# A recurrent state stored by image, 128-column transposes, and another order of loads and stores in the last stage

**Profiler page.** One profiled execution on the slowest core, in us unless ns is written; L12 is line 12 of the kernel. 1 busy time (PEld: TensorE's weight loads), 2 busy tenths in 40 slices (PEclk: granted clock), 3 DMA queues, 4 the chain that ended last, 5 costly groups with the idle time before them and its releaser, 6 DMA issues. The chain is left out here.

```text
span 1312.3 us, 13008 instructions; the slowest of 8 cores (1283.9 to 1312.3 us)
## 1 busy us (share of the span) xinstructions
PE 1056.4 (80%) x4616; PEld 677.6 (52%) x4616; DVE 963.5 (73%) x1261; ACT 804.4 (61%) x911; POOL 420.7 (32%) x355
## 2 busy tenths in 40 slices
PE   3845048989899898998989989615797889989997
PEld 3845035555565555655556555302343334449896
DVE  2667949999999999999999999814455546743432
ACT  1757835667666666666666676311555556678785
POOL 0255741322313223131231312103333344428454
PEclk9877568999999999999999999867899899999999
DMA  6779890223352233522335322059999997737768
GB/s 165 253 223 298 284 317 25 89 82 107 103 172 88 78 110 104 171 90 74 114 104 165 96 69 87 32 155 228 223 226 230 230 218 193 197 103 256 228 200 285
DMA packets 125166, 212.37 MB, mean 162 GB/s; under 512 B 3844, under 2 KB 97054, under 8 KB 117150
## 3 DMA queue, kind: packets, MB, share of 16 engines
q1 hardware_dynamic: 125102, 211.55, 56.8%
HBM read 139.44 MB, written 72.09 MB: 161 GB/s over the span
## 5 line engine op out<-in xcount | busy, mean ns | idle before, releaser
L1020 PE MATMUL pC<-xn,tp 112*128 112x512 f32 x512 | 238.6, 625 | 30.3 <-DMA tp<-in_taps 30.3
L834 POOL TENSOR_TENSOR tmp<-fi 128x512 f32<-128x512 f32 x32 | 40.7, 1271 | 497.1 <-DVE n L812 467.4
L1020 PEld LDWEIGHTS pC<-xn,tp 112*128 112x128 f32 x512 | 100.1, 199 | 157.7 <-issue 114.0
L1205 POOL TENSOR_SCALAR xn<-xg,rstd_x,nmr_x 112x1024 f32<-112x1024 f32 (+1 forms) x128 | 106.4, 850 | 220.2 <-PE pC L1020 112.2
L622 PE MATMUL pZ<-n,nident 128*128 128x512 f32 x192 | 97.4, 617 | 59.3 <-DVE n L811 57.0
L1064 ACT ACTIVATE zt<-pC 64x512 f32<-64x512 f32 x128 | 75.6, 591 | 105.7 <-PE pC L1020 95.8
L711 ACT ACTIVATE tmp<-tmp 128x512 f32<-128x512 f32 x128 | 77.1, 626 | 98.9 <-POOL tmp L837 97.9
L593 PE MATMUL pZ<-first,xnT 128*128 128x256 f32 x512 | 134.9, 387 | 0.0
L1305 ACT ACTIVATE hT<-dT,bias_o,scale_o 64x512 f32<-64x512 f32 x128 | 100.0, 781 | 31.4 <-PE dT L1278 29.6
L1174 DVE TENSOR_TENSOR hs<-zt,pC 64x512 f32<-64x512 f32 x128 | 87.7, 685 | 40.4 <-ACT zt L1064 36.5
L593 PEld LDWEIGHTS pZ<-first,xnT 128*128 128x128 f32 x512 | 99.7, 195 | 19.8 <-issue 0.6
(11 more groups left out here) (149 smaller groups left out, 2300.8 us busy)
## 6 DMA issues: line engine op xcount, KB each, us to landing
xg<-x SPq DMA_DIRECT2D x32, 896.0 KB, 12.8
tabs<-tabs SPq DMA_DIRECT2D x8, 2560.0 KB, 15.0
stage<-tabs SPq DMA_DIRECT2D x16, 1280.0 KB, 9.4
stage<-in_x SPq DMA_DIRECT2D x8, 2048.0 KB, 12.6
stage<-in_x SPq DMA_DIRECT2D x16, 1024.0 KB, 11.4
x<-ot SPq DMA_DIRECT2D x8, 2048.0 KB
xs<-x SPq DMA_DIRECT2D x32, 512.0 KB, 9.2
x1t<-x1n SPq DMA_DIRECT2D x16, 1024.0 KB, 6.6
```

What stands on the lines that cost most here:

```text
L1020: last = pe.matmul(pC[c % NPS][:, :], tp[g % NTP][:, cc, dist, :], xn[g % 2][:, cc, :, :, dist:dist + K], start=dist == 0, stop=dist == 1)
L1205: p.tensor_scalar(view(dst[:, 0, 0, b, to:to + 1], [B * (K + 1), BLK], [BLK * B * (K + 1), CG], [1, k1 - k0]), src[:, :, b, :, k0:k1], rst ...
```

**Old kernel.**

| | before |
|---|---|
| median of 3 runs (lowest to highest) | 1315.21 us (1301.91 to 1318.76) |
| the profiled execution's own time | 1314.67 us |
| its span, slowest core | 1312.3 us |
| spans of the 8 cores | 1283.9 to 1312.3 us |
| PE / DVE / ACT / POOL busy over the span | 80 / 73 / 61 / 32% |
| median landing of a load / a store of the last stage | 6.6 / 8.6 us |

**Reference program.**

```python
gate_A = sigmoid(conv7x7(x, gate_A_kernel))       # circular, per channel
gate_B = sigmoid(conv7x7(x, gate_B_kernel))
b_t = conv7x7(x, B_kernel) * gate_B
a_t = a_spatial * gate_A                          # zero outside a 7x7 patch at the corners
log_z, log_coeffs = -softplus(-a_t), -softplus(a_t)
log_values = log_z + log(softplus(b_t) + 1e-6)
h_final = exp(scan over T = 8 steps of h = exp(log_coeffs) * h + exp(log_values))
return h_final @ W_out + b_out                    # and x + this is the layer's output
```

**Modification.**

`hs` changes from 64 pairs x 512 columns to 128 channels x 256 columns, with image 0 on partitions 0 to 63 and image 1 on 64 to 127. The gate is always in the upper half of the bank and the convolution in the lower. PSUM is taken as three buffers of two banks, for two channels. ScalarE and VectorE work on one image of two channels at a time, once both channels are there. In the last stage a tile has eight rows of both images. A turn is four transposes of 128 x 128, its eviction one activation on 128 partitions. A load and a store are two DMAs of 64 partitions each. There are five buffers; for tile t the queue issues the store of t and then the load of t+3. The scratch of the corner patch is read by TensorE directly, so ScalarE's copy of it goes.

```diff
-        xn = [sb(f"xn{i}", [KIN, CG, BLK, B, K + 1]) for i in range(2)]
+        xn = [sb(f"xn{i}", [KIN, CG, B, BLK, K + 1]) for i in range(2)]
-        zt = [sb(f"zt{i}", [P, PIX]) for i in range(2)]
+        zt = [sb(f"zt{i}", [P, 2, HPIX]) for i in range(2)]
...
-        NPS = 6
-        pC = [ctx.enter_context(nc.psum_tensor(f"pC{i}", [P, 512], F32)) for i in range(NPS)]
+        NPS = 3
+        pC = [ctx.enter_context(nc.psum_tensor(f"pC{i}", [P, 2, B, HPIX], F32)) for i in range(NPS)]
...
-                pe.wait_ge(a_c, 1)
+                pe.wait_ge(xc_in, 16 * B * 4)
...
-                if c >= NPS:
-                    pe.wait_ge(bt_done, c - NPS + 1)
+                if c % 2 == 0 and c // 2 >= NPS:
+                    pe.wait_ge(bt_done, B * (c // 2 - NPS + 1))
                 for dist in range(2):
-                    last = pe.matmul(pC[c % NPS][:, :], tp[g % NTP][:, cc, dist, :], xn[g % 2][:, cc, :, :, dist:dist + K],
+                    last = pe.matmul(pC[c // 2 % NPS][:, c % 2, :, :], tp[g % NTP][:, cc, dist, :], xn[g % 2][:, cc, :, :, dist:dist + K],
                                      start=dist == 0, stop=dist == 1)
...
-                for i in range(2):
-
-                    lo = i * HR
-                    act.wait_ge(conv_done, 2 * q + i + 1)
-                    act.activation(zt[q % 2][lo:lo + HR, :], pC[(2 * q + i) % NPS][HR - lo:2 * HR - lo, :], ACT.Sigmoid).then_inc(z_done, 1)
+                act.wait_ge(conv_done, 2 * q + 2)
+                for b in range(B):
+                    act.activation(zt[q % 2][b * HR:(b + 1) * HR, :, :], pC[q % NPS][HR:2 * HR, :, b, :], ACT.Sigmoid).then_inc(z_done, 1)
...
-                if q == CORNER_IN - 6:
-                    act.wait_ge(xc_in, 16 * B * 4)
-                    act.activation(view(xq[:, 0, 0, 0:1], [C, B * CORNER], [CH, 2], [1, CH]), view(xc[:, 0, 0, 0:1], [C, B * CORNER], [1, 2], [2, CH]),
-                                   ACT.Copy).then_inc(a_c, 1)
...
-                for i in range(2):
-                    lo = i * HR
-                    v.wait_ge(z_done, 2 * q + i + 1)
-                    tts(hs[lo:lo + HR, q, :], zt[q % 2][lo:lo + HR, :], pC[(2 * q + i) % NPS][lo:lo + HR, :], ALU.mult).then_inc(bt_done, 1)
+                for b in range(B):
+                    v.wait_ge(z_done, B * q + b + 1)
+                    tts(hs[b * HR:(b + 1) * HR, 2 * q:2 * q + 2, :], zt[q % 2][b * HR:(b + 1) * HR, :, :], pC[q % NPS][0:HR, :, b, :], ALU.mult).then_inc(bt_done, 1)
...
-    RB = P // HR
-    TILES = BLK // RB * B
+    TILES = BLK
     KQ = 4
     STEPS = K // KQ
-    NX = 4
+    NX, EARLY = 5, 3
...
-        hT = [sb(f"hT{i}", [P, KQ, RB, HR]) for i in range(2)]
-        pT = [ctx.enter_context(nc.psum_tensor(f"dT{i}", [P, RB, KQ, P], F32)) for i in range(2)]
+        hT = [sb(f"hT{i}", [P, KQ, B, HR]) for i in range(2)]
+        pT = [ctx.enter_context(nc.psum_tensor(f"dT{i}", [P, KQ, P], F32)) for i in range(2)]
...
             def load(t):
                 if t >= NX:
-                    sp.wait_ge(y_out[t % NX], 16 * (t // NX))
-                b, _, h = rows(t)
-                sp.dma_start(xt[t % NX][:, :, :], x1n[b, h].rearrange("h r k c -> (h r) k c")).then_inc(x_in[t % NX], 16)
-
-            for t in range(NX - 1):
+                    sp.wait_ge(y_out[t % NX], 16 * B * (t // NX))
+                for b in range(B):
+                    sp.dma_start(xt[t % NX][b * HR:(b + 1) * HR, :, :], x1n[b, t * OH:(t + 1) * OH].rearrange("h r k c -> (h r) k c")).then_inc(x_in[t % NX], 16)
+
+            for t in range(EARLY):
                 load(t)
             for t in range(TILES):
-                if t + NX - 1 < TILES:
-                    load(t + NX - 1)
-                b, _, h = rows(t)
                 sp.wait_ge(v_done, (t + 1) * STEPS)
-                sp.dma_start(y[b, h].rearrange("h r k c -> (h r) k c"), xt[t % NX][:, :, :]).then_inc(y_out[t % NX], 16)
+                for b in range(B):
+                    sp.dma_start(y[b, t * OH:(t + 1) * OH].rearrange("h r k c -> (h r) k c"), xt[t % NX][b * HR:(b + 1) * HR, :, :]).then_inc(y_out[t % NX], 16)
+                if t + EARLY < TILES:
+                    load(t + EARLY)
...
                 if n >= 2:
-                    pe.wait_ge(a_done, 2 * (n - 1))
-                for blk in range(RB):
-                    for k in range(KQ):
-                        col = ((e * RB + blk) * B + b) * K + st * KQ + k
-                        last = pe.transpose(pT[n % 2][0:PAIRS, blk, k, :], hs[:, :, col], s["ident"][:, :])
+                    pe.wait_ge(a_done, n - 1)
+                for k in range(KQ):
+                    last = pe.transpose(pT[n % 2][:, k, :], hs[:, :, n * KQ + k], s["ident"][:, :])
                 last.then_inc(pe_T, 1)
...
-                for par in range(2):
-
-                    act.activation(hT[n % 2][par * PAIRS:(par + 1) * PAIRS, :, :, :].rearrange("p k e m -> p e k m"),
-                                   pT[n % 2][0:PAIRS, :, :, par * HR:(par + 1) * HR], ACT.Identity,
-                                   bias=s["bias_o"][0:PAIRS, :], scale=s["scale_o"][0:PAIRS, :]).then_inc(a_done, 1)
+                act.activation(flat(hT[n % 2][:, :, :, :]), flat(pT[n % 2][:, :, :]), ACT.Identity,
+                               bias=s["bias_o"][:, :], scale=s["scale_o"][:, :]).then_inc(a_done, 1)
...
-        hs = sb("hs", [P, PAIRS, PIX])
+        hs = sb("hs", [P, C, HPIX])
```

More of the change, by code:

```diff
@@ L52 @@
 PIX = BLK * B * K
+HPIX = BLK * K
 PAIRS = CH
@@ L878, in layer1 @@
         NC = CORNER * CORNER
-        xc, xq = (flat(hs[0:CORNER, PAIRS - i * 7:PAIRS - i * 7 + 7, :])[:, 0:B * CORNER * C].rearrange("p (b w c) -> p b w c", b=B, w=CORNER)
-                  for i in (1, 2))
+        xc = flat(hs[0:CORNER, C - 14:C, :])[:, 0:B * CORNER * C].rearrange("p (b w c) -> p b w c", b=B, w=CORNER)
         cn = sb("cn", [C, CORNER, CORNER, B])
         acc, c1, c2 = (sb(n, [C, TAPS, TAPS, B]) for n in ("acc", "c1", "c2"))
-        NPS = 6
-        pC = [ctx.enter_context(nc.psum_tensor(f"pC{i}", [P, 512], F32)) for i in range(NPS)]
+        NPS = 3
+        pC = [ctx.enter_context(nc.psum_tensor(f"pC{i}", [P, 2, B, HPIX], F32)) for i in range(NPS)]
         pX = ctx.enter_context(nc.psum_tensor("pX", [P, 512], F32))
@@ L1005, in corner @@
                         i = (b * CORNER + w) * CORNER
-                        last = pe.transpose(pX[:, i:i + CORNER], xq[:, b, w, :], s["ident"][0:CORNER, 0:CORNER])
+                        last = pe.transpose(pX[:, i:i + CORNER], xc[:, b, w, :], s["ident"][0:CORNER, 0:CORNER])
                 last.then_inc(pe_c, 1)
@@ L1039, in plus @@
             def plus(pairs):
-                act.wait_ge(bt_done, 2 * (pairs[-1] + 1))
-                z = flat(hs[:, pairs[0]:pairs[-1] + 1, :])
+                act.wait_ge(bt_done, B * (pairs[-1] + 1))
+                z = flat(hs[:, 2 * pairs[0]:2 * pairs[-1] + 2, :])
                 act.activation(z, z, ACT.Softplus)
@@ L1058, in _ @@
                 if q >= 2:
-                    act.wait_ge(bt_done, 2 * (q - 1))
-                for i in range(2):
-                    lo = i * HR
-                    act.wait_ge(conv_done, 2 * q + i + 1)
-                    act.activation(zt[q % 2][lo:lo + HR, :], pC[(2 * q + i) % NPS][HR - lo:2 * HR - lo, :], ACT.Sigmoid).then_inc(z_done, 1)
+                    act.wait_ge(bt_done, B * (q - 1))
+                act.wait_ge(conv_done, 2 * q + 2)
+                for b in range(B):
+                    act.activation(zt[q % 2][b * HR:(b + 1) * HR, :, :], pC[q % NPS][HR:2 * HR, :, b, :], ACT.Sigmoid).then_inc(z_done, 1)
                 if q % NB == 0 and q:
@@ L1132, in corner_tap @@
                 if i == 0:
-                    v.wait_ge(a_c, 1 + B)
+                    v.wait_ge(a_c, B)
                 else:
@@ L1149, in coefficients @@
                 if i == 0:
-                    v.wait_ge(a_c, B + 2)
+                    v.wait_ge(a_c, B + 1)
                     tts(acc[:, :, :, :], acc[:, :, :, :], view(s["a_taps"][:, 0:1], [1, TAPS], [TAPS, TAPS], [0, B]), ALU.mult).then_inc(v_c, 1)
                 if i == 1:
-                    v.wait_ge(a_c, B + 4)
+                    v.wait_ge(a_c, B + 3)
                     for k, ins in enumerate((lambda: tts(k2, k1, k1, ALU.mult),
@@ L1204, in _ @@
                     for to, k0, k1 in ((0, 0, K), (K, 0, 1)):
-                        p.tensor_scalar(view(dst[:, 0, 0, b, to:to + 1], [B * (K + 1), BLK], [BLK * B * (K + 1), CG], [1, k1 - k0]),
+                        p.tensor_scalar(view(dst[:, 0, b, 0, to:to + 1], [K + 1, BLK], [BLK * B * (K + 1), CG], [1, k1 - k0]),
                                         src[:, :, b, :, k0:k1], rstd[0:KIN, b, g:g + 1], nmr[0:KIN, b, g:g + 1], ALU.mult, ALU.add).then_inc(xn_done, 1)
 def output(nc, x1n, hs, y, s):
-    RB = P // HR
-    TILES = BLK // RB * B
+    TILES = BLK
     KQ = 4
     STEPS = K // KQ
-    NX = 4
+    NX, EARLY = 5, 3
     with ExitStack() as ctx:
```

(54 more changed lines are left out.)

**After the run.** The kernel now needs 1.4% less time.

| | before | after |
|---|---|---|
| median of 4 runs each (lowest to highest) | 1316.99 us (1301.91 to 1327.02) | 1289.34 us (1287.89 to 1291.88) |
| profiled execution, slowest core's span | 1312.3 us | 1289.9 us |
| mean span of the 8 cores in it | 1295.8 us | 1277.5 us |

The ratio is 0.986 with a 95% interval of 0.9815 to 0.9906, by which the kernel is 12 to 24 us faster; runs disturbed on one die are left out of it, and it is not the quotient of the two medians above. The metric is the slowest of eight cores, and which core is last, and by how much, changes from run to run: before, the slowest one began its last stage 16.5 us after the mean of the eight (1173.8 against 1157.3 us), after the change 9.0 us (1165.0 against 1156.0). The mean span, which has little of that scatter, fell by 18.3 us.

A forecast was written before the change was run, and what follows sets the result against it. Serialized stores with TensorE close behind bound the last stage, then transfers: 1179 us + 16 x 6.6 = 106 us + about 3 us gives 1288 instead of 1312.3, some 25 us off; 1315.2 less 25 is 1290 us, range 1274 to 1306.

The forecast's parts named there:

- the prediction's sum: Last stage: first load landed at 1179 us, 16 tiles x 6.6 = 106 us, about 3 us of last store: 1288 us.
- the tile is bounded by its stores, then by TensorE: Last stage before the change: stores one after the other, some 9 us a tile; TensorE close behind at 7.5 us.
- TensorE falls to 1.45 us a step: Last stage: halved turns, 68.7 us to about 34, take TensorE from 1.88 to 1.45 us a step, 5.8 a tile.
- set no pace, as said: Last stage: GpSimd needs 4 x 1.318 = 5.3 us a tile and is no limit.
- then the transfers bound it, 2.1 MB at 320 GB/s, 6.6 us a tile: Last stage after the change: transfer of 2.1 MB a tile is what is left, estimated at 320 GB/s, 6.6 us.
- The strongest counter-argument: Last stage: eight cores already draw what memory yields, tiles stay near 9 us, about 1318 us; no separate chance given.
- the opening and the tail: Last stage's ends: starts at 1174 us, first load landed at 1179 us; about 3 us of last store beyond the tiles.
- the convolution loses 0 to 3 us by the coarser buffers: Layer 2's convolution: TensorE stays full; paired evictions with three double buffers leave ScalarE less slack, costing 0 to 3 us.

**Why the prediction was right, and what was off in it.**

The prediction was 1290 us from a gain of 25 us, by the last stage alone; the median was 1289.34 us. Time and direction hold. The size of the gain does not hold as well as the median makes it look: the ratio of 0.986 is 18 us, the stage gave 17.1 us as a mean of the cores against the 24.5 us that the prediction's sum had for it (114 instead of 138.5 us). The mean span of the cores fell by 18.3 us, and what is left of the 27.7 us between the medians is the scatter of the slowest core. That the median came within 1 us of the forecast was luck in part: the forecast started from the 1315.2 us of three runs, and two later series of the same kernel had medians of 1308.1 (10 runs) and 1311.1 us (5 runs), so a gain that was taken too large was subtracted from a start that lay 4 to 7 us too high.

**The main cause of the measured outcome** is that the stores no longer run one after the other, while TensorE was at the same time made fast enough to use it. The old queue waited in front of each load for the store of the tile before, and its own next store stood behind that wait: 96.5 us of waiting. With all of the change but the new order of the queue the last stage took 154.7 us; with the order too, 121.4 us. And the order needs the faster steps: alone, on the old layout, it brought the stage from 138.5 only to 131.3 us, where TensorE is busy without a break. Halved turns under the old order brought 0.3 us (154.7 against 155.0 us, both with split DMAs). Two limits stood one behind the other, the stores at 9.3 us a tile in the middle of the stage (8.1 over all of it) and TensorE at 7.6, and only both together gave 6.67. The new layout with whole DMAs and the old order was not run; that it would bring little is argued from this pair. Nor were the new order and the fifth buffer tried apart.

**Step: the tile is bounded by its stores, then by TensorE.** Right. Some 9 us a tile were forecast for the stores, and the ten middle tiles took 9.3. The queue's order alone, with its fifth buffer, gave 7.63 us a tile, where 7.5 was read from TensorE's 1.88 us a step.

**Step: TensorE falls to 1.45 us a step.** Right: the chain shows turn and product in 0.58 + 0.89 us once TensorE runs free, 1.47 us. ScalarE's one eviction of 0.79 us is hidden, and GpSimd's 5.1 us a tile, though they stand in the chain behind a late load, are less than the 6.67 us of a tile and set no pace, as said.

**Step: then the transfers bound it, 2.1 MB at 320 GB/s, 6.6 us a tile.** Right: 6.67 us, with a DMA share of about 1. Loads issued a tile earlier with a sixth buffer landed later (14.5 instead of 10.3 us), took the tile to 6.53 us and left the kernel's mean span within 0.3 us. The strongest counter-argument, that eight cores could draw no more than before, falls: 211 GB/s became 269 to 334.

**The step that failed: the opening and the tail.** The prediction's sum took the first load as landed 5 us after its issue, as before, and 3 us for the last store beyond. That makes 5.2 + 6.6 = 11.8 us to the first finished tile, where 15.1 were measured, and 6.2 us passed behind the last one instead of 3. That is 6.5 of the 7.4 us by which the stage was longer than the sum (the fifteen tiles have the other 1.0). Some 2 us of it the sum had too small already: the kernel before, with whole DMAs, took 12.5 us to its first finished tile and 4.7 us behind the issue of its last store. The rest has its cause in a part of the diff that the prediction never looked at: loads and stores became two DMAs of 64 partitions. Put alone into the old kernel, that split made a tile 8.97 instead of 8.09 us, the stage 155.0 instead of 138.5, and the whole kernel 1.08% slower (0.49 to 1.67%). Taken out of the changed kernel, it gave back 2.6 us in the opening, 1.8 in the tail and 0.3 a tile, a stage of 111.6 instead of 120.8 us on the same four cores; the mean span of the whole kernel fell by 5.1 us only. So the change holds, by the last stage, a gain of about 27 us and a loss of about 9, where by the whole kernel the loss is 5. With the old queue the same split cost the stage 16.5 us. With the new one loads and stores run together in the middle of the stage, and there it costs 0.3 us a tile.

**Step: the convolution loses 0 to 3 us by the coarser buffers.** Right at its lower end, as it lost nothing: VectorE waited 45.8 instead of 36.5 us for ScalarE, but TensorE stayed full and the convolution took 263.7 against 265.1 us, less than the cores differ among each other.

**What to carry to other kernels.**

An in-order queue that waits for a buffer holds back everything behind the wait, here by 96.5 us in 12 waits: put the store ahead of a load that may wait, and give the load a buffer that came free earlier. When a second limit stands close behind the first, a change to either alone shows little, so cost them together and test them together. A mean over a stage can hide the limit: 8.1 us a tile was 9.3 in the middle and 4.2 at the end. Read the shape of every DMA in a diff, not its bytes alone: how many partitions it touches decided between 224 and 419 GB/s for loads alone, and one whose outermost dimension was 2 moved 54.

**What the runs showed of the hardware.**

**Half of the partitions, about half of the rate.** With only loads under way, at a full DMA share, two 512 KB DMAs of 64 partitions in place of one of 1 MB moved 224 GB/s instead of 419 (core 0, the kernel before with and without the split). A packet of 8 KB took 0.57 us (median) instead of 0.31 in that stretch, and the small packets that complete a DMA took under 1% of the engines' time in both, so the data packets themselves got slower, not the number of DMAs too large. Nor is it the smaller size of a DMA: one of 512 KB from 128 partitions, the store of `x1n` issued at 671.6 us in the kernel before, ran at about 400 GB/s on the same core. A last store took 6.2 instead of 4.3 to 4.7 us to the end. With loads and stores together the difference is small: some 311 against 326 GB/s. Why the packets take longer no run here shows.

The Trainium skill, page "DMA: Bandwidth & Descriptors", section "Rules for kernel authors", advises one 128-partition transfer in place of two to disjoint halves, as the halves share the same 16 engines and so serialize. The trace agrees with the advice, and by the measured rate it is more than the sharing: two that only took turns on the same engines would together have kept the 419 GB/s.

**An outermost dimension of 2.** One DMA of 128 partitions over two images, 64 rows from each, ran at a DMA share of 0.13 and 54 GB/s, and the kernel took 1803.56 us instead of 1289.34.
